# Expert blocks walked from both ends, and the first and last expert's weights requested during routing

**Profile.** The page is one execution under the profiler, slowest core; times in us unless marked ns, Lnnn a source line. Parts: engine busy times, 40 slices in busy tenths (PEclk is TensorE's granted clock), DMA queues, the critical chain, the costliest instruction groups (busy, mean ns, idle before and its releaser), DMA issues. The chain is left out here.

```text
span 1577.4 us, 30672 instructions
## 1 busy us (share of the span) xinstructions
PE 1309.2 (83%) x10198; PEld 1165.7 (74%) x10198; DVE 925.5 (59%) x1428; ACT 789.3 (50%) x1580; POOL 463.4 (29%) x547
## 2 busy tenths in 40 slices
PE   8899999999994399994648988888681699999990
PEld 6698888888883399994536666665481699999980
DVE  3636666656573455555556668676557255555555
ACT  1334444444441277882644544543250577887770
POOL 2400111111111122222255477575410222222224
PEclk9999999999997699997579999999985899999995
DMA  8300000000002345423000000000010512241226
GB/s 255 96 2 1 7 8 10 7 7 7 8 10 68 130 148 163 136 93 75 21 0 0 1 1 1 1 1 0 1 64 1 198 61 72 97 153 37 91 90 192
DMA packets 44673, 91.21 MB, mean 58 GB/s; under 512 B 10780, under 2 KB 31033, under 8 KB 39976
## 3 DMA queue, kind: packets, MB, share of 16 engines
q1 hardware_dynamic: 36008, 67.50, 13.4%
q0 software_dynamic: 6720, 18.36, 3.6%
q10 hardware_dynamic: 1856, 4.19, 0.7%
HBM read 189.51 MB, written 16.60 MB: 131 GB/s over the span
## 5 line engine op out<-in xcount | busy, mean ns | idle before, releaser
L1914 PE MATMUL ffn_ps<-ffn_xbT,ffn_w 128*128 128x128 f32 x2240 | 266.5, 278 | 2.2 <-DMA ffn_bias<-in_b 2.2
L1914 PEld LDWEIGHTS ffn_ps<-ffn_xbT,ffn_w 128*128 128x128 f32 x2240 | 260.5, 195 | 2.9 <-issue 2.7
L1980 DVE TENSOR_TENSOR ffn_hid_low<-ffn_hid,ffn_hid_high 128x1024 fp32r<-128x1024 f32 x70 | 85.8, 1226 | 206.7 <-ACT ffn_hid_high L1956 206.7
L1950 ACT ACTIVATE ffn_hid<-ffn_ps,ffn_bias 128x128 f32<-128x128 f32 x560 | 159.7, 369 | 93.8 <-PE ffn_ps L1914 93.8
L1985 DVE TENSOR_TENSOR ffn_w_low<-ffn_w,ffn_w_high 128x2048 fp32r<-128x2048 f32 x70 | 160.5, 2292 | 38.0 <-ACT ffn_w_high L1962 38.0
L1927 PE MATMUL ffn_ps<-ffn_w_high,ffn_hid_high 128*128 128x256 f32 x560 | 167.1, 298 | 13.4 <-issue 6.7
L1822 POOL DMA_INDIRECT ffn_y_rows<-ffn_yb,ffn_target x70 | 69.3, 990 | 346.0 <-DVE ffn_yb L1974 346.0
L1927 PE MATMUL ffn_ps<-ffn_w_low,ffn_hid_high 128*128 128x256 f32 x560 | 161.0, 288 | 0.0
L1927 PE MATMUL ffn_ps<-ffn_w_high,ffn_hid_low 128*128 128x256 f32 x560 | 160.9, 287 | 0.0
L1962 ACT ACTIVATE ffn_w_high<-ffn_w 128x2048 fp32r<-128x2048 f32 x70 | 133.2, 1902 | 0.0
L1927 PEld LDWEIGHTS ffn_ps<-ffn_w_high,ffn_hid_high 128*128 128x128 f32 x560 | 109.4, 195 | 19.4 <-issue 19.2
(11 more groups left out here) (261 smaller groups left out, 3369.6 us busy)
## 6 DMA issues: line engine op xcount, KB each, us to landing
ffn_w<-in_W SPq DMA_DIRECT2D x140, 1024.0 KB
ffn_bias<-in_b SPq DMA_DIRECT2D x70, 128.0 KB
patches<-in_patchesT SPq DMA_DIRECT2D x22, 333.0 KB
ffn_yg<-ffn_y_rows SPq DMA_DIRECT2D x21, 288.0 KB, 4.0
ffn_x_rows<-attn_xr SPq DMA_DIRECT2D x22, 111.0 KB
ffn_x_rows<-ln_xn SPq DMA_DIRECT2D x22, 111.0 KB
out<-h SPq DMA_DIRECT2D x7, 288.0 KB
ffn_xb<-ffn_x_rows,ffn_source POOLq DMA_INDIRECT x70, 2.9
```

Source lines behind the costliest of these rows:

```text
L1914: mm = nc.tensor.matmul(ps1[:, (s * NU + u) % 4, q * BLOCK:(q + 1) * BLOCK], w1[:, s, kc, f * 128:(f + 1) * 128], xbT[:, s, kc, :], start= ...
L1950: ins = nc.scalar.activation(hid[:, f, :], ps1[:, (s * NU + u) % 4, q * BLOCK:(q + 1) * BLOCK], ACT.Silu, bias=bias1[:, s, f:f + 1])
L1980: nc.vector.tensor_tensor(hidl[:, k % 2, :, :], hid[:, :, :], hidh[:, k % 2, :, :].bitcast(F32), ALU.subtract).then_inc(hid_low, 1)
```

**Timings so far.**

- median of 3 runs: 1583.36 us (1580.97 to 1584.52)
- profiled execution, its own time: 1579.21 us
- span in the profile: 1577.4 us
- TensorE busy: 83%
- VectorE, ScalarE, GpSimd busy: 59%, 50%, 29%
- mean granted TensorE clock: 0.911 of full
- first expert phase, first transpose to last: starts at 534.3 us, about 6.7 us a block
- second expert phase: starts at 1231.7 us
- DMA traffic from 1230 to 1240 us: 340 GB/s
- row gather of a block, from issue to landing, median: 2.9 us

**Reference program.**

```python
# first mixture, top 1 of E = 8; xn is normalised x
scores = softmax(xn @ gate_w.T)                      # [64*37, 8]
for e in range(E):
    h  = silu(xn @ W1[e] + b1[e])                    # 256 -> 1024
    ye = h @ W2[e] + b2[e]                           # 1024 -> 256
    out = where(argmax(scores) == e, ye, out)
out = out * max(scores)

# second mixture, top 2 of 8
logits = silu(xt @ rw1 + rb1) @ rw2 + rb2
w = softmax(where(in_top_2, logits, -inf))
h  = silu(einsum('nd,edh->enh', xt, we1) + be1[:, None, :])
eo = einsum('enh,ehd->end', h, we2) + be2[:, None, :]
y = xt + einsum('ne,end->nd', w, eo)
```

**Modification.**

- The blocks are walked from both ends: the even lane goes 0, 1, 2, ... and the odd lane goes down from the last block.
- The weight and bias buffers and their semaphores move from `experts` to `allocate`, which runs before routing. `load_guessed` requests W1, b1, W2 and b2 of expert 0 into the first buffer and of expert 7 into the second, 4.2 MB, at the start of SyncE's work in `choose_top1` and in `route_top2`. The first two blocks load again only if their expert is another.
- ScalarE and VectorE split W2 of the first two blocks one step earlier than before.

```diff
--- before.py
+++ after.py
@@ -878,6 +878,7 @@
 
         @block.sync
         def _(sp):
+            ffn.load_guessed(sp)
             later.issue(sp)
 
         @block.vector
@@ -1596,6 +1599,28 @@
         self.source = sb(n + "_source", [128, self.groups], mybir.dt.uint32, c=c)
         self.target = sb(n + "_target", [128, self.groups], mybir.dt.uint32, c=c)
         self.expert = sb(n + "_expert", [128, self.blocks], mybir.dt.int32, c=c)
+        sem = self.g["sem"]
+        self.w1 = sb(n + "_w1", [128, 2, KD, F], c=c)
+        self.w2 = sb(n + "_w2", [128, 2, KF, D], c=c)
+        self.bias1 = sb(n + "_bias1", [128, 2, KF], c=c)
+        self.bias2 = sb(n + "_bias2", [128, 2, D], c=c)
+        self.w1_in = [sem(f"{n}_w1_in{j}", c) for j in range(2)]
+        self.w2_in = [sem(f"{n}_w2_in{j}", c) for j in range(2)]
+        self.bias2_in = [sem(f"{n}_bias2_in{j}", c) for j in range(2)]
+
+    GUESS = (0, E - 1)
+
+    def load_guessed(self, sp):
+
+
+        a = self.g["a"]
+        W1, b1, W2, b2 = (a[k + self.suffix] for k in ("W1_", "b1_", "W2_", "b2_"))
+        for s, e in enumerate(self.GUESS):
+            sp.dma_start(self.w1[:, s, :, :], W1[e]).then_inc(self.w1_in[s], 16)
+            sp.dma_start(self.bias1[:, s, :], b1[e]).then_inc(self.w1_in[s], 16)
+            sp.dma_start(self.w2[:, s, :, :], W2[e]).then_inc(self.w2_in[s], 16)
+            sp.dma_start(self.bias2[:, s, :], b2[e].unsqueeze(0).broadcast_to([128, D]))\
+                .then_inc(self.bias2_in[s], 16)
 
     def place(self, g):
 
@@ -1744,10 +1769,8 @@
         rest = IMAGES * TOK - whole * TT
         parts = [(i, min(i + PART, whole)) for i in range(0, whole, PART)]
         with ExitStack() as c:
-            w1 = sb(n + "w1", [128, 2, KD, F], c=c)
-            w2 = sb(n + "w2", [128, 2, KF, D], c=c)
-            bias1 = sb(n + "bias1", [128, 2, KF], c=c)
-            bias2 = sb(n + "bias2", [128, 2, D], c=c)
+            w1, w2, bias1, bias2 = self.w1, self.w2, self.bias1, self.bias2
+            w1_in, w2_in, bias2_in = self.w1_in, self.w2_in, self.bias2_in
             xb = sb(n + "xb", [128, 2, SUB, D], c=c)
             xbT = sb(n + "xbT", [128, 2, KD, BLOCK], c=c)
             hid = sb(n + "hid", [128, KF, BLOCK], c=c)
@@ -1759,15 +1782,12 @@
             ps1 = pb(n + "ps1", [128, 4, 512], c=c)
             ps2 = pb(n + "ps2", [128, 2, 512], c=c)
             psX = pb(n + "psX", [128, 512], c=c)
-            w1_in = [sem(f"{n}w1_in{j}", c) for j in range(2)]
-            w2_in = [sem(f"{n}w2_in{j}", c) for j in range(2)]
             xb_in = [sem(f"{n}xb_in{j}", c) for j in range(2)]
             turned = sem(n + "x_turned", c)
             xT_kept = sem(n + "xT_kept", c)
             filled1 = sem(n + "filled1", c)
             kept1 = sem(n + "kept1", c)
             hid_high, hid_low, w2_high, w2_low = (sem(n + k, c) for k in ("hid_high", "hid_low", "w2_high", "w2_low"))
-            bias2_in = [sem(f"{n}bias2_in{j}", c) for j in range(2)]
             filled2 = sem(n + "filled2", c)
             kept2 = sem(n + "kept2", c)
             stored = [sem(f"{n}stored{j}", c) for j in range(2)]
@@ -1796,6 +1816,10 @@
 
                 for share, done in zip(shares, (added, added_pool)):
                     eng.wait_ge(done, C * sum(i < tiles for i in share))
+
+            def loads(b, k, one):
+
+                return since(b, k, one) + one
 
             def since(b, k, one):
 
@@ -1842,7 +1866,7 @@
                         at = slice(b, b + 1) if isinstance(b, int) else bass.ds(b, 1)
                         return sp.value_load(self.expert[0:1, at], min_val=0, max_val=E - 1)
                     e = load(b)
-                    return e, None if isinstance(b, int) and b < 2 else e != load(b - 2)
+                    return e, e != (self.GUESS[b] if isinstance(b, int) and b < 2 else load(b - 2))
 
                 def load1(b, k):
                     s = k % 2
@@ -1905,7 +1929,7 @@
                 def up(b, k):
                     s = k % 2
                     pe.wait_ge(xT_kept, b + 1)
-                    pe.wait_ge(w1_in[s], since(b, k, 32))
+                    pe.wait_ge(w1_in[s], loads(b, k, 32))
                     for u in range(NU):
                         reused(pe, kept1, b, 4 // NU, NU, u - NU + 1)
                         for q in range(FB):
@@ -1941,7 +1965,7 @@
 
                 def activate(b, k):
                     s = k % 2
-                    act.wait_ge(w1_in[s], since(b, k, 32))
+                    act.wait_ge(w1_in[s], loads(b, k, 32))
                     reused(act, hid_low, b, 1)
                     for u in range(NU):
                         act.wait_ge(filled1, b * NU + u + 1)
@@ -1957,16 +1981,23 @@
 
                 def split_w2(b, k):
                     s = k % 2
-                    act.wait_ge(w2_in[s], since(b, k, 16))
+                    act.wait_ge(w2_in[s], loads(b, k, 16))
                     reused(act, filled2, b, 2, SUB, 0)
                     nc.scalar.activation(w2h[:, s, :, :], w2[:, s, :, :], ACT.Copy).then_inc(w2_high, 1)
-                run(act, NB, 2, [(0, keep_xT), (1, activate), (1, split_w2)])
+                def first_splits(b, k):
+                    if isinstance(b, int) and b < 2:
+                        split_w2(b, k)
+
+                def later_splits(b, k):
+                    if not (isinstance(b, int) and b < 2):
+                        split_w2(b, k)
+                run(act, NB, 2, [(0, first_splits), (0, keep_xT), (1, activate), (1, later_splits)])
 
             @block.vector
             def _(dve):
                 def keep_y(b, k):
                     s = k % 2
-                    dve.wait_ge(bias2_in[s], since(b, k, 16))
+                    dve.wait_ge(bias2_in[s], loads(b, k, 16))
                     if not (isinstance(b, int) and b < 2):
                         dve.wait_ge(stored[s], since(b, k, 16 * SUB) - 16 * SUB)
                     for j in range(SUB):
@@ -1984,7 +2015,14 @@
                     dve.wait_ge(w2_high, b + 1)
                     nc.vector.tensor_tensor(w2l[:, k % 2, :, :], w2[:, k % 2, :, :],
                                             w2h[:, k % 2, :, :].bitcast(F32), ALU.subtract).then_inc(w2_low, 1)
-                run(dve, NB, 2, [(1, rest_of_hid), (1, rest_of_w2), (2, keep_y)])
+                def first_rests(b, k):
+                    if isinstance(b, int) and b < 2:
+                        rest_of_w2(b, k)
+
+                def later_rests(b, k):
+                    if not (isinstance(b, int) and b < 2):
+                        rest_of_w2(b, k)
+                run(dve, NB, 2, [(0, first_rests), (1, rest_of_hid), (1, later_rests), (2, keep_y)])
                 taken = 0
 
                 def statistics(upto):
@@ -2040,8 +2078,7 @@
     def lanes(choices):
 
         blocks = (choices * IMAGES * TOK - E) // BLOCK + E
-        half = -(-blocks // 2)
-        order = [n // 2 + (n % 2) * half for n in range(blocks)]
+        order = [blocks - 1 - n // 2 if n % 2 else n // 2 for n in range(blocks)]
         return np.tile(np.array(order, np.float32), (128, 1))
 
     a = {
```

**Predicted.** The prediction took routing (small VectorE operations and barriers), then TensorE in the expert blocks, as the bound. 16 us added less 12.6 removed gave +3.4 us, so 1587 us, range 1576 to 1595.

**After the run.** Run time went up by 1.7%.

The changed kernel took 1610.9 us (median; 1608.68 to 1612.27) against 1583.94 us of the kernel before, run beside it: a ratio of 1.017, 95% interval 1.0149 to 1.0191. It is 27 us slower, where 3.4 us had been forecast. The profiled execution has a span of 1608.2 us, 30.8 us more than before; that is 4 us more than the medians differ, as the profiled execution before (1579.21 us) was one of the shorter ones.

What follows compares the result with a forecast made beforehand.

Steps and rivals of the forecast that it cites:

- the stores of the top-2 routing, queued behind the early weights, cost 6 us: Top-2 routing: early weights land near 1157, ahead of tile 0's store; four slots give no slack; 6 us added.
- the request in the top-1 routing costs 10 us: Top-1 routing: 4.2 MB ahead of SyncE's issues take 12 us at 340 GB/s, about 10 reaching the barrier.
- each head of an expert phase gives 6.3 us, 3.5 from a faster gather of rows and 2.8 from splitting W2 into its high and low halves earlier: Both expert-phase heads: first block starts 3.5 us earlier, early W2 split gives 2.8; 6.3 us twice, some 12.6 removed.
- the order of the blocks is worth nothing, and TensorE is nearly gapless behind the heads: Expert blocks: new order loads about as many experts as the old, TensorE nearly gapless behind the heads; given nothing.

**Why the forecast of +3.4 us was wrong, and where the 27 us come from.**

**The main cause.** The weights requested at the start of the top-2 routing stand in SyncE's queue ahead of the stores of the normalised tiles. VectorE writes these tiles into four slots and waited 11.19 us for the first to come free; TensorE, with nothing to do for 7.93 us, fell from 2.4 GHz (a granted clock of 1.00) to the lower of its two clocks (1.2 GHz, 0.50) and kept it for the rest of this routing, where a tile then took about 2.75 us instead of mostly 1.45 to 1.6. The phase took 76.8 us instead of 44.5. With only this request moved behind the stores the kernel took 1578.86 us instead of 1610.9, and the phase 44.6 us. With the stores still behind the weights but 64 unused matrix products on TensorE during the wait, it took 1594.23 us, 16.7 less than the changed kernel, with a clock of 1.00 and the phase at 57.8 us. So of the loss in this phase about 10 us are the wait and about 22 us the clock: tile 4 came 10.3 us later after the start of the phase (16.2 against 5.9 us), and the rest of the phase took 60.6 instead of 38.5 us.

In the two profiled executions the sum comes out so: 32.4 us lost in the top-2 routing and 12.1 in the top-1 routing, 12.6 and 6.1 gained in the two expert phases, and 5.1 lost in stretches that are not explained; that is 30.9 us, against 27 between the medians.

The Trainium skill, "TensorE: Matmul & The Clock Gate", section "HAM oscillation — how this bites in real kernels", describes the first half of this: a DMA wait between short stretches of matmuls throttles the engine, and the next stretch starts at the low clock. The trace agrees: 1.00 from 1156 to 1157 us, 0.57 over six us of the wait, 0.50 behind it. The Trainium skill, "TensorE: Matmul & The Clock Gate", section "What's actually happening", has the clock come back once the engine is busy. Here it didn't in over 40 us of busy TensorE (0.50 from 1165 to 1210 us), and the measurement decides; behind a wait of 2.70 us in the first expert phase of another run (that with the new order of blocks alone) it did come back, to 1.00 by 661 us.

**Step: the stores of the top-2 routing, queued behind the early weights, cost 6 us.** This is the step that failed. The wait was foreseen (the stores queue behind 4.2 MB, and four slots give no slack) but mis-sized, 10.3 us instead of 6: the forecast had the weights landed 12.4 us after their first request, and the first slot came free 16.2 us after it. The second effect was put at nothing: a wait that runs TensorE dry also took its clock, 22 us more. The whole term is 32.4 us. The rows for it were at hand: the same loop began at 0.50 before and was at 1.00 only by about 1153 us, so its pace hung on the clock. The Trainium skill, "DMA: Bandwidth & Descriptors", section "Queues, rings and completion order", says that each DMA engine takes the descriptors of a ring in order. That the store of tile 0, issued at 1152.25 us, freed its slot only at 1164.68 agrees with it.

**Step: the request in the top-1 routing costs 10 us.** Right, a little small: 12.1 us. There eight requests (4.2 MB) stand ahead of the Mamba layer's weights in SyncE's queue, its issues stick (3.48 us for one), and the barrier waits for SyncE: VectorE stood idle 19.94 us there instead of 7.85. Whether the number of requests or their bytes makes them stick was not tried. With this request moved into the placing phase, where SyncE had nothing to do, the kernel took 1599.22 us, 11.7 less, and the placing grew by nothing.

**Step: each head of an expert phase gives 6.3 us, 3.5 from a faster gather of rows and 2.8 from splitting W2 into its high and low halves earlier.** About right. From the first gather to the end of the first block it was 26.7 us before and 19.1 after in the first mixture, 25.2 and 19.0 in the second; that is 7.6 and 6.2 us, 13.8 against 12.6. In the second the gather gave 2.8 us instead of 3.5 (6.38 to 3.61), and the split of W2, 2.8 us as forecast (0.51 and 2.30), left the chain altogether.

**Step: the order of the blocks is worth nothing, and TensorE is nearly gapless behind the heads.** The first half is right: alone the order gave 1585.74 us against 1583.47 (ratio 1.0017, 1.0000 to 1.0033). After the traces I took 5 us of the first expert phase for its doing; that run refuted it. The second half missed one gap. Where both lanes of blocks, the even and the odd one, change expert one after the other, TensorE waited 2.22 us for W1 before and 2.70 with the order alone, and ran the 32 up products behind it in 5.46 us instead of 3.83; the order only moved the place.

**What stays open.** The first expert phase gained 12.6 us, 5.0 more than its head. 3.6 of these are the interval at that double change of expert, 7.4 us against 11.0: the wait for W1 is 2.0 us shorter (0.21 against 2.22), and with the clock at 1.00 behind it the up products are 1.6 us faster. The interval is shorter in all four kernels with early requests (7.3 to 9.7 us) and not with the order alone (11.5 us). Which part of the change brings W1 sooner was not tried, nor why one wait of 2.59 us left the clock at 1.00 and one of 2.22 us did not.

**What to carry to other kernels.**

A prefetch isn't free because the DMA engines are idle: ask what else goes through the same queue in the next ten microseconds, and whose slots wait for that. Put it behind such stores or into a phase in which the issuing engine has nothing to do; here, each alone, the first gave back 32 us and the second 12. The two together were not run; if they add, the kernel takes about 1567 us (1610.9 less 32.0 and 11.7), an estimate. And where a new wait runs TensorE dry in a loop that it bounds, add to the wait what the loop can cost at half the clock, taken from rows at that level; here that was the whole rest of the loop, 22 us behind a wait of 10.

**What was not expected of the hardware.**

- The same loop holds either clock. Fed without a gap it went from 0.50 at its start to 1.00 and ran there with 100 matmuls in 10 us; after one gap of 7.93 us it ran at 0.50 with 54 in 10 us, TensorE busy 10.00 of 10.00 us, and didn't recover before the loop ended. Products that nobody reads, put into the gap, kept it at 1.00 and made the kernel 16.7 us faster. In the first expert phase, behind a wait of 2.70 us, which ended at 654.72 us, it fell as well, to 0.64, but was at 1.00 from 661 us on. What the clock needs to come back was not tried.
- Between 1150 and 1154 us 378 GB/s were moved, and a store issued behind the weights waited them out; the eight requests ahead of it had taken only about 0.44 us each to issue. So short issues were no sign here that the transfers behind them would land soon.
